# Graph attention finish, query and key projections and attention sweep in one block of three tile groups

**Profiler page.** The page is one execution under the profiler, slowest core; times in us unless marked ns, Lnnn a source line. Parts: engine busy times, 40 slices in busy tenths (PEclk is TensorE's granted clock), DMA queues, the critical chain, the costliest instruction groups (busy, mean ns, idle before and its releaser), DMA issues. The chain is left out here.

```text
span 2358.3 us, 43346 instructions
## 1 busy us (share of the span) xinstructions
PE 1874.0 (79%) x16047; PEld 1424.5 (60%) x16048; DVE 1777.8 (75%) x1733; ACT 1183.7 (50%) x2152; POOL 124.3 (5%) x222
## 2 busy tenths in 40 slices
PE   3566665898788888888888888925999997698794
PEld 2466665444566667666676667623888886355452
DVE  4999997002699999999999999664788785571474
ACT  1466665001677767777776776614666663101001
POOL 4000000000000000000000000000000000110120
PEclk9899999899999999999999999977999998799797
DMA  3599998999044431344421442116555530691591
GB/s 107 160 251 250 251 251 222 273 272 201 1 114 115 113 82 48 98 113 113 113 55 60 113 113 87 30 35 134 119 113 132 117 84 3 271 407 54 246 406 71
DMA packets 483113, 341.92 MB, mean 145 GB/s; under 512 B 323240, under 2 KB 475072, under 8 KB 476400
## 3 DMA queue, kind: packets, MB, share of 16 engines
q1 hardware_dynamic: 480688, 338.56, 51.5%
q0 software_dynamic: 720, 1.77, 0.3%
q10 hardware_dynamic: 1648, 0.83, 0.1%
HBM read 214.12 MB, written 127.01 MB: 145 GB/s over the span
## 5 line engine op out<-in xcount | busy, mean ns | idle before, releaser
L1180 ACT ACTIVATE exponentials<-gr_ps,att_cols 128x256 f32<-128x256 f32 (+1 forms) x1300 | 493.1, 492 | 184.3 <-PE gr_ps L1037 182.7
L1037 PE MATMUL gr_ps<-ident,gr_r 128*128 128x128 f32 x2500 | 381.1, 292 | 69.0 <-DVE gr_r L1368 67.2
L1037 PEld LDWEIGHTS gr_ps<-ident,gr_r 128*128 128x128 f32 x2500 | 283.7, 147 | 152.6 <-issue 130.9
L1068 PE MATMUL gr_ps<-exponentials,heads 128*33 128x128 f32 x5000 | 363.6, 277 | 14.0 <-DVE exponentials L1375 14.0
L1375 DVE SCALAR_TENSOR_TENSOR exponentials<-exponentials,gr_count_t 128x3072 f32<-128x3072 f32 (+1 forms) x104 | 348.8, 3354 | 19.9 <-ACT exponentials L1180 15.8
L1339 DVE CUSTOM_DVE_ANT_0 gr_unread<-gr_src_rows,gr_closed 128x3125 bf16<-128x3125 f32 (+1 forms) x100 | 344.1, 3441 | 12.1 <-ACT gr_src_rows L1230 11.7
L518 PE MATMUL bm_ps<-bm_hot 128*100 128x100 bf16 (+1 forms) x3168 | 222.2, 225 | 119.8 <-DVE bm_hot L476 119.8
L1068 PEld LDWEIGHTS gr_ps<-exponentials,heads 128*33 128x33 f32 x5000 | 254.2, 110 | 80.7 <-issue 56.2
L518 PEld LDWEIGHTS bm_ps<-bm_hot 128*100 128x100 bf16 x3168 | 205.6, 125 | 136.3 <-DVE bm_hot L476 136.3
L552 ACT ACTIVATE bm_stage<-bm_ps 96x800 f32<-96x800 f32 x264 | 206.0, 829 | 137.0 <-PE bm_ps L518 135.6
L758 PE MATMUL sage_ps<-sage_counts,sage_parts 128*128 128x400 bf16 x1200 | 208.8, 338 | 14.7 <-DVE sage_counts L792 14.7
(11 more groups left out here) (310 smaller groups left out, 1805.3 us busy)
## 6 DMA issues: line engine op xcount, KB each, us to landing
sage_ring<-count_by_source SPq DMA_DIRECT2D x50, 1600.0 KB, 8.5
adjacency<-bm_stage SPq DMA_DIRECT2D x264, 300.0 KB, 3.3
gr_count<-adjacency SPq DMA_DIRECT2D x25, 1600.0 KB, 13.5
ar_counts<-adjacency SPq DMA_DIRECT2D x25, 1600.0 KB, 8.4
count_by_source<-gr_count_t SPq DMA_DIRECT2D x12, 3200.0 KB, 17.2
gr_src_rows<-adjacency SPq DMA_DIRECT2D x20, 1600.0 KB, 14.9
gr_count_t<-adjacency SPq DMA_DIRECT2D x5, 1600.0 KB, 15.0
fg_node<-gat_node_sums SPq DMA_DIRECT2D x1, 1650.0 KB, 6.2
```

The costliest lines, as they stand in the source:

```text
L1037: last = pe.transpose(ps[:, i % RINGS, c:c + P], r[:, j, s * P:(s + 1) * P], k.ident[:])
L1068: last = pe.matmul(ps[j * PAIR:j * PAIR + C + 1, 7, 0:P], heads[:, h, s, :], e[:, s, j * P:(j + 1) * P], start=s == 0, stop=s == NT - 1, s ...
L1180: last = act.activation(e[:, s, 0:w], ps[:, i % RINGS, c:c + w], ACT.Exp, bias=cols[:, h, s:s + 1])
```

**Old kernel.**

| what | before |
|---|---|
| median of 3 runs | 2363.03 us (2361.61 to 2365.1) |
| the profiled execution, its own time | 2360.08 us |
| its span | 2358.3 us |
| PE busy | 1874.0 us (79%) |
| DVE busy | 1777.8 us (75%) |
| ACT busy | 1183.7 us (50%) |
| granted TensorE clock, mean | 0.944 |

**Reference program.**

```python
# GAT layer: node sums per head divided by their weight sum, then
out = segment_sum(h[src] * alpha, dst) + gat_bias
out = out + x @ skip_W + skip_b
x = layernorm(x + (layernorm(out) * ln_g + ln_b))
# attention layer
Q, K, V = x @ Wq, x @ Wk, x @ Wv
e = sum(Q[receiver] * K[sender], -1) * d ** -0.5
w = exp(e - segment_max(e, receiver)[receiver])
attn = segment_sum(w * V[sender]) / segment_sum(w)
x = layernorm(x + (x + attn @ Wo))
```

**Modification.** The finish of GAT, the projections and the attention sweep become one block. The work on X runs in tile groups 0-11, 12-19 and 20-24. Wq Wk^T is multiplied once, so that queries come through one joint matrix and the keys are X^T itself. The node sums of the full supertiles, the vectors and the weights are fetched in the block of the row sweep; the last node sums stay in SBUF. The sum of X and the bias `ln_b` is made at that block's end. The first four count rows are loaded at the start of the new block, two of them once their buffers are free.

```diff
+                if is_super(g, LAST):
+                    for i in range(TWO):
+                        sp.wait_ge(node_stored[i], LAST * TWO * 16)
+                    sp.dma_start(count[:, 1, 0:HEADS * FULL_NODES].rearrange("p (h c) -> p h c", h=HEADS), k.node_d
+                                 ).then_inc(nodes_in, 16)
...
+            sp.dma_start(k.skip_w[:], k.L1_gnn_skip_W).then_inc(next_in, 16)
+            for n, v in enumerate((k.L1_gnn_gat_bias, k.L1_gnn_skip_b, k.L1_gnn_ln_g, k.L1_gnn_ln_b)):
+                sp.dma_start(k.vecs[:, n], v.partition_broadcast(P)).then_inc(next_in, 16)
+            for n, v in enumerate((k.L2_gnn_Wq, k.L2_gnn_Wk)):
+                sp.dma_start(k.wqk[:, n], v).then_inc(next_in, 16)
...
+                if is_super(g, LAST):
+                    place = k.last_node[:, h, :]
+                else:
+                    need(act, node_stored[h % TWO], (g * TWO + h // TWO) * 16)
+                    place = node[:, h % TWO, :]
+                act.activation(place, ps[:, 6, 0:w * (C + 1)], ACT.Copy).then_inc(kept, 1)
 
...
+            dve.wait_ge(next_in, 7 * 16)
+            dve.wait_ge(turned_n, counts_done(LAST))
+            dve.wait_ge(masked, LAST * TWO + 1)
+            dve.tensor_tensor(count[:, 0].rearrange("p (t d) -> p t d", d=D), k.X[:],
+                              k.vecs[:, 3].unsqueeze(1).to_broadcast([P, NT, D]), ALU.add)
...
-def finish_gat(nc, k):
-def attention_project(nc, k, QN, KT):
...
+        GROUPS = ((0, 12), (12, 20), (20, 25))
+        CHUNKS = ((0, 1, 2), (3, 4, 5), (6, 7))
+        CHUNK_BANK = (0, 1, 2, 3, 4, 7, 5, 6)
...
-            def load(t, u, lap):
-                sp.wait_ge(weighed, t * 2 + 2)
-                load_rows(sp, counts[:, u, :], k.count_rs, t).then_inc(loaded[u], 16)
-
-            each_tile_of(sp, load)
+            def load(t, u):
+                load_rows(sp, counts[u], k.count_rs, t).then_inc(loaded[u], 16)
+            load(0, 0)
+            load(1, 1)
+            sp.wait_ge(nodes_used, 1)
+            load(3, 3)
+            sp.wait_ge(x_b_used, len(GROUPS))
+            load(2, 2)
+            with sp.Fori(0, LAPS) as lap:
+                for u in range(RING):
+                    t = lap * RING + u
+                    sp.wait_ge(weighed, t * 2 + (2 * RING + 2))
+                    load(t + RING, u)
+            for t in range(LAPS * RING, NT - RING):
+                sp.wait_ge(weighed, t * 2 + (2 * RING + 2))
+                load(t + RING, t % RING)
...
+            def turn_old(n):
+                for t in range(*GROUPS[n]):
+                    b, c = tile_columns(t)
+                    last = pe.transpose(ps[:, b, c:c + P], k.X[:, t, :], k.ident[:])
+                last.then_inc(old_turned, 1)
+            def skip(n):
+                pe.wait_ge(old_out, n + 1)
+                for t in range(*GROUPS[n]):
+                    b, c = tile_columns(t)
+                    last = pe.matmul(ps[:, b, c:c + D], k.XT[:, t * P:(t + 1) * P], k.skip_w[:], start=True, stop=True)
+                last.then_inc(projected, 1)
+            def turn_x(n):
+                pe.wait_ge(x_ready, n + 1)
+                for t in range(*GROUPS[n]):
+                    b, c = tile_columns(t)
+                    last = pe.transpose(ps[:, b, c:c + P], k.X[:, t, :], k.ident[:])
+                last.then_inc(x_turned, 1)
+            def queries(n):
+                pe.wait_ge(xt_out, n + 1)
+                for b in CHUNKS[n]:
+                    pe.matmul(ps[:, CHUNK_BANK[b], 0:CW], joint[:], k.XT[:, b * CW:(b + 1) * CW], start=True, stop=True
+                              ).then_inc(query_made, 1)
...
+            for n in range(2):
+                last = pe.transpose(ps[:, 7, n * D:(n + 1) * D], k.wqk[:, n], k.ident[:])
+            last.then_inc(w_turned, 1)
+            for n in range(len(GROUPS)):
+                turn_old(n)
+            pe.wait_ge(w_out, 1)
+            pe.matmul(ps[:, 7, 2 * D:3 * D], wqk_t[:, 0], wqk_t[:, 1], start=True, stop=True).then_inc(joined, 1)
+            for n in range(len(GROUPS)):
+                skip(n)
+            pe.wait_ge(joint_out, 1)
+            turn_x(0)
+            queries(0)
+            turn_x(1)
+            queries(1)
+            pe.wait_ge(query_out, 5)
             score(0, 0, 0)
+            turn_x(2)
+            queries(2)
             score(0, 0, 1)
             score(1, 1, 0)
+            pe.wait_ge(query_out, NCW)
...
+            def take_turned(n, turned_by, out):
+                first, end = GROUPS[n]
+                act.wait_ge(turned_by, n + 1)
+                act.activation(k.XT[:, first * P:end * P], flat(ps)[:, first * P:end * P], ACT.Copy).then_inc(out, 1)
+            def deviate(layer, n):
+                tiles = slice(*GROUPS[n])
+                act.wait_ge(var_ready, layer * len(GROUPS) + n + 1)
+                act.activation(norm.root[:, tiles], norm.var[:, tiles], ACT.Sqrt, scale=1.0 / D, bias=eps[:]
+                               ).then_inc(root_ready, 1)
+            def normalise_tiles(layer, n, dst, ready):
+                act.wait_ge(mean_ready, layer * len(GROUPS) + n + 1)
+                for t in range(*GROUPS[n]):
+                    last = act.activation(dst[:, t], T[:, t], ACT.Identity, scale=norm.root[:, t:t + 1],
+                                          bias=norm.mean[:, t:t + 1])
+                last.then_inc(ready, 1)
+            def take_queries(n):
+                for b in CHUNKS[n]:
+                    act.wait_ge(query_made, b + 1)
+                    act.activation(QN[:, b * CW:(b + 1) * CW], ps[:, CHUNK_BANK[b], 0:CW], ACT.Copy).then_inc(query_out, 1)
+            act.wait_ge(big_set, 2)
+            act.activation(spare[:], eps[:], ACT.Sqrt)
+            act.wait_ge(w_turned, 1)
+            act.activation(wqk_t[:].rearrange("p n d -> p (n d)"), ps[:, 7, 0:2 * D], ACT.Copy).then_inc(w_out, 1)
+            for n in range(len(GROUPS)):
+                take_turned(n, old_turned, old_out)
+            act.wait_ge(joined, 1)
+            act.activation(joint[:], ps[:, 7, 2 * D:3 * D], ACT.Copy, scale=-float(D) ** -0.5).then_inc(joint_out, 1)
             mask(0, 0, 0)
+            for n in range(len(GROUPS)):
+                deviate(0, n)
+                normalise_tiles(0, n, T, centred)
             mask(1, 1, 0)
+            deviate(1, 0)
+            normalise_tiles(1, 0, k.X, x_ready)
+            take_turned(0, x_turned, xt_out)
+            deviate(1, 1)
+            take_queries(0)
+            take_turned(1, x_turned, xt_out)
+            deviate(1, 2)
+            take_queries(1)
+            take_turned(2, x_turned, xt_out)
+            act.activation(spare[:], eps[:], ACT.Exp)
+            take_queries(2)
...
+            def begin_sums():
+                steps.step(dve.tensor_tensor(k.vecs[:, 0], k.vecs[:, 0], k.vecs[:, 1], ALU.add))
+                dve.tensor_scalar(inv[:, :, 0:NT - 1], node[:, :, :, C], 1e-16, None, ALU.add)
+                steps.step(dve.tensor_scalar(inv[:, :, NT - 1:NT], k.last_node[:, :, C:C + 1], 1e-16, None, ALU.add))
+                steps.step(dve.reciprocal(inv[:], inv[:]))
+                for h in range(HEADS):
+                    last = dve.tensor_tensor(T[:, 0:NT - 1, h * C:(h + 1) * C], node[:, h, :, 0:C],
+                                             inv[:, h, 0:NT - 1].unsqueeze(2).to_broadcast([P, NT - 1, C]), ALU.mult)
+                last.then_inc(nodes_used, 1)
+                steps.step(dve.tensor_tensor(T[:, NT - 1].rearrange("p (h c) -> p h c", c=C), k.last_node[:, :, 0:C],
+                                             inv[:, :, NT - 1:NT].to_broadcast([P, HEADS, C]), ALU.mult))
+                steps.step(dve.tensor_tensor(T, T, k.vecs[:, 0].unsqueeze(1).to_broadcast([P, NT, D]), ALU.add))
+            def add_skip(n):
+                own = slice(*GROUPS[n])
+                dve.wait_ge(projected, n + 1)
+                steps.step(dve.tensor_tensor(T[:, own], T[:, own], tiles_of(ps)[:, own], ALU.add))
+            def measure_norm(n):
+                first, end = GROUPS[n]
+                own = slice(first, end)
+                for t in range(first, end):
+                    last = dve.bn_stats(norm.s6[:, t, :], T[:, t, :])
+                steps.step(last)
+                dve.tensor_tensor(norm.mean[:, own], norm.s6[:, own, 1], norm.s6[:, own, 4], ALU.add)
+                dve.tensor_tensor(norm.dif[:, own], norm.s6[:, own, 1], norm.s6[:, own, 4], ALU.subtract)
+                steps.step(dve.tensor_tensor(norm.var[:, own], norm.s6[:, own, 2], norm.s6[:, own, 5], ALU.add))
+                steps.step(dve.scalar_tensor_tensor(norm.dif[:, own], norm.dif[:, own], D / 4.0, norm.dif[:, own], ALU.mult,
+                                                    ALU.mult))
+                dve.tensor_tensor(norm.var[:, own], norm.var[:, own], norm.dif[:, own], ALU.add).then_inc(var_ready, 1)
+            def centre(layer, n):
```

(134 more changed lines are left out.)

**Predicted.** The prediction took a serial chain, no single engine, to bound the kernel where the change acts, and TensorE the sweep behind it. The first transposition coming about 35 us earlier gave 2363.0 - 35 = 2328 us, range 2320 to 2338.

**Effect.** The kernel now needs 1.6% less time.

| what | before | after |
|---|---|---|
| median | 2362.32 us | 2323.1 us (2318.59 to 2327.74, 4 runs) |
| the profiled execution, its own time | 2360.08 us | 2323.95 us |
| its span | 2358.3 us | 2322.2 us |
| PE, DVE, ACT busy | 1874.0, 1777.8, 1183.7 us | 1865.2, 1770.6, 1193.4 us |
| granted TensorE clock, mean | 0.944 | 0.942 |

The ratio of the times is 0.9835, 95% interval 0.9815 to 0.9854: about 39 us less, with 34 to 44 us inside the interval. The two traces differ by 36.1 us. The busy times of the engines moved by 10 us at most, so most of what went is waiting.

The account below looks back on a forecast made before the run.

Parts of the forecast that it names:

- a serial chain does and no engine: From the start of the finish to the sweep's first transposition, 100.9 us pass in a serial chain; no single engine bounds it.
- the sweep behind it would cost the same: Attention sweep: bound by TensorE, 153.8 of 155 us; it keeps its matmuls and should cost the same.
- 8.3 us of waiting for loads and a pass of 3.5 us leaving the chain: Start of the finish: VectorE's 8.3 us wait and the 3.5 us x + bias pass go; sums start at about 1543.
- all 25 tiles of the first normalisation at 0.39 us each: First normalisation: ScalarE makes all tiles, some 10 us, where 14 ran beside them on VectorE; gives back much of the overlap.
- The first group of the new X: Second normalisation: its group 0 is ready at 1583.
- query chunk 5: Query projections: chunk 5 comes at 1594.
- the first reduction at 1597: First score pass: counts long masked, so reduced at 1597 instead of 1630.1, 33 us sooner.
- the first transposition of the sweep: Start of the attention sweep: with the second half of the scores, about 35 us earlier, at 1608.5.
- The gain of that stretch: From the start of the finish to the sweep's first transposition: 35 us, the whole forecast gain.
- TensorE's clock stays low through this stretch in both: Between finish and attention sweep: TensorE's clock stays low before and after the change; no size given.
- some slack: Row sweep: additional fetches ahead of its first count rows have some us of slack.
- The strongest way to the other side: Early fetches and node load delay the row sweep, small grouped steps stretch the chain back: about 2368 us; slower 0.02.

**Why the prediction was right, and where a step of it missed.**

The main cause of the gain is that five pieces were taken out of one serial chain, between the last node sums of the row sweep and the first transposition of the attention sweep. That stretch took 103.14 us and takes 68.19. No engine is busy through the whole of it (VectorE, the busiest, was for 60.3 us of the 103.1), so each piece counts nearly in full. With one piece put back at a time it grows by 10.9 us (count rows asked for only when X is finished), 7.9 us (whole arrays in place of three tile groups), 6.9 us (node sums loaded in the new block), 5.9 us (queries and keys projected apart) and 4.1 us (sum of X and the bias in the new block). With all five put back it is 103.24 us, and the kernel's time is that of before (ratio 1.0, interval 0.9989 to 1.001). So joining the three blocks without moving a piece brought no gain that can be seen; the interval leaves room for 2.6 us.

**What bounds the kernel there.** The forecast said that a serial chain does and no engine, and that the sweep behind it would cost the same. Both held: the rest of the kernel behind the first transposition took 714.4 us before and 714.1 after. In one part of the chain, though, the chain is VectorE itself: from the start of the sums to the end of its share of X it was busy 44.4 us of 46.6 before. What shortens that part is less work for VectorE, or a first group that need not wait for the rest.

**The terms ahead of the projections.** The forecast had 8.3 us of waiting for loads and a pass of 3.5 us leaving the chain, 11.8 us; up to the adding of the skip projection 11.96 us left it. The pass of 3.5 us is the price of one fp32 pass over 3200 columns. The Trainium skill, "VectorE: DVE Perf Modes", section "The TRN2 errata — SBUF-src ops pay a fixed extra latency per instruction", gives such an addition (N + 151) / 0.96 ns, that is 3490 ns by an estimate from that page; the trace agrees with 3.49 us. By the same trace, a pass cut into the three groups costs 1.75, 1.22 and 0.81 us, 0.3 us more in all, so cutting was cheap.

**ScalarE's share.** The forecast let ScalarE take all 25 tiles of the first normalisation at 0.39 us each; it took 4.72 us for 12. The Trainium skill, "ScalarE: Activation LUTs", section "What ACT_TABLE_LOAD costs", gives 186 ns plus 0.833 ns per column, 93 ns more per pointer operand and 93 ns of overlap; two such operands make it 386 ns for 128 columns by an estimate, and the trace has 393. The forecast said that this gives back much of the overlap. It gives back 3.7 us: twice VectorE waits for a root behind those tiles, 2.0 and 1.7 us. The longest wait for a root, 5.5 us, lies in the second normalisation, where the root of the second group stands behind the 12 tiles of the first and the copy of their X^T; the forecast did not name it. Whether the old split inside the groups would be faster was not run.

**The groups.** With whole arrays and the old split in their place the stretch is 7.9 us longer. Of this, 2.8 us are gone before the skip projection is added, as VectorE waits for it. Another 3.9 us come from there to the first transposition of the new X (34.5 us for 25 tiles, 30.6 for the first 12), and 1.9 us from there to the first reduction, where the query passes also ran at a lower clock (0.77). Behind the first reduction 0.8 us come back.

**The points in time.** The first group of the new X was put at 1583 and its transposition began at 1581.6; the copy of query chunk 5 was put at 1594 and began at 1593.3; the first reduction at 1597 and it was 1596.4; the first transposition of the sweep at 1608.5 and it was 1608.1. The row sweep ended 0.9 us sooner in this execution, which is in these differences. The gain of that stretch was put at 35 us and was 34.95. That close a hit is partly luck, because of the step that follows.

**The step that missed** is "TensorE's clock stays low through this stretch in both". It does not stay low in either. Before, the granted clock was 1.00 over both projections and the first scores, and 0.56 over the second half of the scores, behind 10.5 us without a matmul while the count rows came in: eight passes took 5.21 us. After, the counts are there, TensorE goes on, and the same passes run at 1.00 in 2.85 us. From the first reduction to the first transposition it took 13.81 us before and takes 11.64, about 2.2 us less. The clock is the reason: these eight passes are 2.4 us shorter and the next eight 0.3 us, and 0.5 us are lost again because the last query passes now stand ahead of them. The forecast put that point about 2 us further ahead than the first reduction, but named no cause that could give it, and a clock that stays low gives none: the size was right by luck. With the count rows asked for late in the change, the passes are back at 5.59 us and 0.52. The Trainium skill, "TensorE: Matmul & The Clock Gate", section "What's actually happening", has two states of the clock, 1.2 and 2.4 GHz, and the lower one for an engine that has been idle; the windows agree, with 0.50 where the twelve transpositions follow 30.7 us without a matmul, 1.00 over the query chunks and the second half of the scores, and values between the two in other windows.

**The extra fetches.** The forecast gave the early fetches ahead of the row sweep some slack. The copies of the last node sums came at 1539.9 us in the change and 1540.7 before. Over the traces of all kernels they came at 1539.9 to 1542.7 with early fetches, and at 1540.7 and 1542.2 without any. So no cost of the fetches shows against that spread. The strongest way to the other side, a delay there with small steps that stretch the chain back to its length, did not happen.

**The whole time.** 2328 us was forecast and 2323.1 measured. The gain by the medians is 39.2 us, by the traces 36.1. The interval of the ratio, 34 to 44 us, holds both, and the forecast's 35 too, so no cause is looked for in the difference.

**What to carry to other kernels.**

Between two sweeps that each keep an engine busy, look for the chain from the last result of one to the first work of the other, and list what in it depends on nothing new: loads of weights and vectors, the next sweep's first rows and their masks, sums with values long known. Here four such pieces and the cutting into groups were worth 35 us and added up one by one, while merging blocks without moving anything showed no gain. Cutting the arrays into groups was worth 8 of the 35: look at which work, in the order in which one engine does it, the other then waits for.

**What the hardware showed beyond that.**

A long gap in TensorE's work can be paid twice: once as the wait, and again in the matmuls behind it. With the count rows asked for late, TensorE had 7.7 us without a matmul; the first reduction came 8.4 us later and the first transposition 10.9 us, because eight passes went from 2.85 us at clock 1.00 to 5.59 us at 0.52. A short gap did not always cost that: behind 2.2 us without a matmul, eight such passes took 4.33 us in the change (window at 0.66) and 2.92 us with whole arrays in place of groups (1.00).

The same work can also lose to the clock though the gap before it is no longer. With only the blocks joined, and 38.8 us without a matmul ahead of them instead of 41.0, the same 25 transpositions took 5.48 us at 0.53 where they had taken 4.24 us at 0.68, and the 16 passes behind them 7.33 us where they had taken 5.64. These 2.9 us used up the 2.3 us won ahead of them and the 0.6 us won at the block border behind them. With the sum of X and the bias put back into the new block, six passes for three query chunks took 4.16 us at 0.54 where the change has 2.28 us at 1.00. What decides where the clock rises is not shown by these runs; but a saving of 2 us just ahead of matmuls that follow a long idle time did not arrive here.
